# Four-node last ranges in the adjacency-matrix build of a four-layer graph network

### What is the reference?

```python
edge_index = jnp.stack([src, dst])
x = _layernorm(x + _L0_gnn_ref(x, W, attn_w, rel_emb, bias_w, src, dst, edge_type_40))   # attention over edges
x = _layernorm(x + _L1_gnn_ref(x, edge_index, W_l, W_r))                                 # mean over edges
x = _layernorm(x + _L2_gnn_ref(x, edge_index, edge_weight, ...))                         # three graph convolutions
x = _layernorm(x + _L3_gnn_ref(x, edge_index, edge_attr_64, ...))                        # filtered messages
# _L1: segment_sum(x[src], dst)              -> counts matrix  C[src, dst] = number of edges
# _L2: segment_sum(x[src] * w[:, None], dst) -> weights matrix W[src, dst] = sum of edge weights
dst = minimum(int(6250 * uniform ** 2), 49999)   # low node numbers have more edges
```

### What was edited?

The last window of a tile's reach is taken at half its width, four nodes of eight (196 columns), for the first 512 tiles (64 trips of the ring) and the last 392. There the matmul reads and writes the first four of every eight columns, so both operands become strided. VectorE still writes all 784 or 1,176 columns of a tile: `make_tiles` is only given the width in columns where it was given the number of windows. A tile whose destinations reach past its range, counted from the eight-node boundary of the tile before, now has to send the kernel to the path that builds all windows again; this is checked tile by tile with new VectorE operations on one partition of 1,568 values, in the block ahead of the build.

```diff
+NARROW_TRIPS = 64
+HALF = WN // 2
@@ check ahead of the build, VectorE
+                e.tensor_copy(runs[:, 1, :], base_tab[:, :])
+                e.drain()
+                e.scalar_tensor_tensor(out=runs[:, 1, :], in0=runs[:, 1, :], scalar=-float(WN), in1=runs[:, 0, :],
+                                       op0=ALU.mult, op1=ALU.add)
+                e.drain()
+                ahead = float(-2 * WN)
+                e.tensor_scalar(behind[0:1, 0:NARROW_TRIPS * RING], runs[:, 1, 0:NARROW_TRIPS * RING],
+                                ahead + (SPAN - 2) * WN + HALF, None, ALU.is_ge)
+                e.tensor_scalar(behind[0:1, NARROW_TRIPS * RING:WIDE_TRIPS * RING],
+                                runs[:, 1, NARROW_TRIPS * RING:WIDE_TRIPS * RING],
+                                ahead + (SPAN - 1) * WN, None, ALU.is_ge)
+                e.tensor_scalar(behind[0:1, WIDE_TRIPS * RING:NT], runs[:, 1, WIDE_TRIPS * RING:NT],
+                                ahead + (SPAN - 1) * WN + HALF, None, ALU.is_ge)
+                e.drain()
+                e.tensor_reduce(late[:, 1:2], behind[0:1, :], AX, ALU.max)
+                e.drain()
+                e.tensor_tensor(late[:, 0:1], late[:, 0:1], late[:, 1:2], ALU.max)
+                e.drain()
@@ one-hot matrices, VectorE
-                def make_tiles(i, spans):
+                def make_tiles(i, width):
...
-                            e.tensor_scalar(ring[:, at:at + spans * WC], iota_h[:, 0:spans * WC],
+                            e.tensor_scalar(ring[:, at:at + width], iota_h[:, 0:width],
                                             slot_at[:, bass.ds(t + k, 1)], None, ALU.is_equal).then_inc(s_made, 1)
...
-                    make_tiles(i, SPAN - 1)
+                    make_tiles(i, (SPAN - 1) * WC)
...
-                    make_tiles(i, SPAN)
+                    make_tiles(i, SPAN * WC)
@@ matmuls, TensorE
-                def add_tile(i, k, spans):
+                def add_tile(i, k, spans, last_wide):
...
                     for m in range(4):
                         for v in range(spans):
-                            ins = e.matmul(banks[:, bass.ds(to[v], 1), int(m > 0), 0:WC].rearrange("p a x -> p (a x)"),
-                                           lhsT=slots[:, k, m * P:(m + 1) * P],
-                                           rhs=slots[:, k, 4 * P + v * WC:4 * P + (v + 1) * WC],
+                            into_bank = banks[:, bass.ds(to[v], 1), int(m > 0), 0:WC]
+                            of_slot = slots[:, k, 4 * P + v * WC:4 * P + (v + 1) * WC]
+                            if v == spans - 1 and not last_wide:
+                                into_bank = into_bank.rearrange("p a (q n) -> p (a q) n", n=WN)[:, :, 0:HALF]
+                                of_slot = of_slot.rearrange("p (q n) -> p q n", n=WN)[:, :, 0:HALF]
+                            else:
+                                into_bank = into_bank.rearrange("p a x -> p (a x)")
+                            ins = e.matmul(into_bank, lhsT=slots[:, k, m * P:(m + 1) * P], rhs=of_slot,
                                            start=False, stop=False, skip_group_check=True)
...
-                for lo, hi, spans in ((0, WIDE_TRIPS, SPAN - 1), (WIDE_TRIPS, TRIPS, SPAN)):
+                for lo, hi, spans, last_wide in ((0, NARROW_TRIPS, SPAN - 1, False),
+                                                 (NARROW_TRIPS, WIDE_TRIPS, SPAN - 1, True),
+                                                 (WIDE_TRIPS, TRIPS, SPAN, False)):
```

More of the change, by code:

```diff
@@ L839, in _ @@
                 with e.Fori(0, NB) as b:
-                    make_tiles(b * 2 + PLACE_AT, SPAN - 1)
-                    make_tiles(b * 2 + (PLACE_AT + 1), SPAN - 1)
+                    make_tiles(b * 2 + PLACE_AT, (SPAN - 1) * WC)
+                    make_tiles(b * 2 + (PLACE_AT + 1), (SPAN - 1) * WC)
                     place_bucket(b)
@@ L906, in _ @@
                         for k in range(RING):
-                            add_tile(i, k, spans)
+                            add_tile(i, k, spans, last_wide)
                 e.wait_ge(s_gone, NW + 4)
```

### Where does the old version spend its time?

The page is one execution under the profiler, slowest core; times in us unless marked ns, Lnnn a source line. Parts: engine busy times, 40 slices in busy tenths (PEclk is TensorE's granted clock), DMA queues, the critical chain, the costliest instruction groups (busy, mean ns, idle before and its releaser), DMA issues. The chain is left out here.

```text
span 8737.4 us, 141891 instructions
## 1 busy us (share of the span) xinstructions
PE 7098.8 (81%) x36451; PEld 4292.8 (49%) x36452; DVE 3479.0 (40%) x5857; ACT 2532.5 (29%) x4139; POOL 5659.5 (65%) x5492
## 2 busy tenths in 40 slices
PE   1998888888888752388799999999997888888886
PEld 0554444444444422277644444444445565665554
DVE  4887777776444433455621000000003233322223
ACT  4012234556555531165400000000002322332232
POOL 4887888787777730021266766767666777777775
PEclk6999999999999975699999999999998999999998
DMA  4233344556556654354489999999993222222222
GB/s 121 62 104 116 133 160 172 183 207 242 194 208 224 219 176 151 115 175 151 153 306 334 331 337 324 350 338 331 342 325 103 77 77 76 77 77 76 76 77 66
DMA packets 565597, 1608.55 MB, mean 184 GB/s; under 512 B 115426, under 2 KB 313986, under 8 KB 521807
## 3 DMA queue, kind: packets, MB, share of 16 engines
q1 hardware_dynamic: 383332, 1239.32, 40.7%
q0 software_dynamic: 178752, 364.79, 13.6%
q10 hardware_dynamic: 3312, 1.94, 0.1%
HBM read 1122.61 MB, written 483.04 MB: 184 GB/s over the span
## 5 line engine op out<-in xcount | busy, mean ns | idle before, releaser
L895 PE MATMUL wide<-ring 128*128 128x392 bf16 x14112 | 2502.9, 339 | 504.6 <-DVE ring L823 257.0
L496 POOL DMA_INDIRECT z_got<-z_table,z_idx x1568 | 2102.2, 1341 | 595.1 <-issue 428.5
L895 PEld LDWEIGHTS wide<-ring 128*128 128x128 bf16 x14112 | 1408.3, 100 | 1599.0 <-issue 852.3
L1798 POOL DMA_INDIRECT sorted_recs<-dn_rec_in,type_f x1568 | 1528.2, 975 | 716.7 <-issue 444.5
L1889 POOL DMA_INDIRECT l_rows<-h_table,l_recs x1568 | 1583.2, 1010 | 520.4 <-issue 477.2
L1613 PE MATMUL wide<-stream,X 128*128 128x512 f32 (+1 forms) x2548 | 1047.2, 571 | 22.9 <-DVE X L1739 18.2
L371 PE MATMUL wide<-l_rows,l_onehot 128*128 128x128 f32 x3904 | 583.9, 311 | 375.7 <-DVE X L384 375.5
L1065 POOL TENSOR_TENSOR rows<-rows,rel 128x256 f32<-128x256 f32 x196 | 134.9, 689 | 1042.4 <-DMA rows<-z_edges 523.9
L1988 DVE TENSOR_TENSOR l_rows<-l_filters,l_rows 128x1024 f32<-128x1024 f32 x196 | 241.0, 1229 | 1351.9 <-DMA l_rows<-h_table,l_recs 1334.3
L1613 PEld LDWEIGHTS wide<-stream,X 128*128 128x128 f32 x2548 | 468.1, 191 | 568.2 <-issue 548.2
L371 PEld LDWEIGHTS wide<-l_rows,l_onehot 128*128 128x128 f32 x3904 | 534.5, 220 | 418.8 <-DVE X L384 418.7
(11 more groups left out here) (303 smaller groups left out, 6443.2 us busy)
## 6 DMA issues: line engine op xcount, KB each, us to landing
stream<-w_dense SPq DMA_DIRECT2D x252, 1792.0 KB, 9.0
stream<-c_dense SPq DMA_DIRECT2D x84, 1792.0 KB, 8.5
z_edges<-z_got POOLq DMA_DIRECT2D x196, 520.0 KB
rows<-z_edges SPq DMA_DIRECT2D x196, 520.0 KB
c_dense<-A SPq DMA_DIRECT2D x49, 1568.0 KB
w_dense<-A SPq DMA_DIRECT2D x49, 1568.0 KB
c_dense<-H SPq DMA_DIRECT2D x49, 1568.0 KB
w_dense<-H SPq DMA_DIRECT2D x49, 1568.0 KB
```

The costliest lines, as they stand in the source:

```text
L496: e.indirect_dma_start(out=z_got[:, s, t, :], out_offset=None, in_=z_table, in_offset=bass.IndirectOffsetOnAxis(ap=z_idx[:, s, t:t + 1], a ...
L895: ins = e.matmul(banks[:, bass.ds(to[v], 1), int(m > 0), 0:WC].rearrange("p a x -> p (a x)"), lhsT=slots[:, k, m * P:(m + 1) * P], rhs=slo ...
L1798: e.indirect_dma_start(out=sorted_recs, out_offset=bass.IndirectOffsetOnAxis(ap=pos_i[:, g * TILES + t:g * TILES + t + 1], axis=0), in_=re ...
```

### How long did it take before?

| What | Value |
| --- | --- |
| median time of 3 runs | 8725.04 us (8722.36 to 8737.37) |
| the profiled execution | 8739.11 us, span 8737.4 us |
| TensorE / VectorE / ScalarE / GpSimd busy in the span | 81% / 40% / 29% / 65% |
| build matmuls, L895, 128x392 | 14,112, first at 219.7 us, last at 3181.3 us |
| one build matmul, median | 329 ns (they overlap: 8 start in some 1.5 us) |
| gathers of GpSimd, L496 | 1,568, first at 83.9 us, last at 3147.4 us |
| one gather, shortest / median / mean | 942 / 1028 / 1341 ns |
| TensorE idle before L895 | 504.6 us, of it 257.0 for the ring (50 times), 93.6 for cleared windows (52 times) |
| one operation of 1x784 f32 in the check ahead of the build | 0.56 to 0.96 us, the last at 188.9 us |

### What did the forecast say?

The prediction had TensorE pace the build but GpSimd's gathers cap the gain: 55 us of slack, less 7 for the check, plus 2 for a quieter end, gives 50 us; 8675 us, range 8650 to 8705.

### What happened to the run time?

The kernel needs nearly the same time, 0.43% less.

The kernel takes 8691.93 us (median, 8687.53 to 8705.02) against 8734.24 us for the kernel before, timed beside it. The ratio is 0.9957 with a 95% interval of 0.9946 to 0.9968, some 38 us less (28 to 47 us). The profiled execution has a span of 8685.9 us.

The account below looks back on a forecast made before the run.

Parts of the forecast that it names:

- capped by GpSimd's gathers: End of the build: gathers beside TensorE end as late as before, so the next stage gains about 55 us at most.
- some 80 ns saved on each half matmul: Build, TensorE: 3,616 halved matmuls save 80 ns each, from 184 ns between full ones; some 290 us at most.
- The forecast's way to a slower kernel: Build: strided operands stream no faster, TensorE gains nothing, the check alone makes it 8732 us; slower 0.05.
- TensorE would end the build 120 to 180 us sooner: Build: what TensorE keeps of 290 us at most after VectorE and waits for ScalarE take some back.
- TensorE's busy share: Build: TensorE, busy 352 of 382 us early and 244 of 300 us late, sets the pace.
- VectorE would take the gain: First 320 tiles: VectorE still writes full windows, busy 331 of 382 us, so they gain little over 30 us.
- VectorE hold the ring: Tiles after the first 320: VectorE's placing of edges holds the ring; no separate size given.
- TensorE would wait more for ScalarE late: Late build: ScalarE's windows, 171 of 300 us busy, are waited for more; no size given for the wait.
- slack of 55 us: End of GpSimd's chain: last store issues at 3156.7 us, some 6 us to land, next stage at 3218.1 us.
- The check costs about 7 us: Ahead of the build: new check adds about 7 us, some five operations at doubled table times, delaying the gathers too.
- a quieter end returns 2: End of the build: landing beside fewer stores returns a few us of the 7.8 us wait, 2 in the sum.

### Why the number was right and its main step wrong

The forecast was some 50 us less: TensorE's matmuls done 120 to 180 us sooner, and the gain capped by GpSimd's gathers. Measured were some 38 us (28 to 47); that this lies near 50 is luck, since the cap did not set it.

The main cause of the 38 us: halving columns shortened TensorE's own work as planned, 78 ns for each of 3,616 matmuls (from 166 ns between starts to 88), 282 us in all, but only some 50 us of that shortened the build, because for most tiles the pace is set by register work in TensorE's instruction queue. Of these 50 us some 20 went again, ahead of the build and behind it, and the next stage started 30 us sooner; the rest of the 38 lies within the interval and the spread of the code behind the build.

- *Strided operands stream as fast for their columns, some 80 ns saved on each half matmul.* Right: 88 ns for 196 columns against 166 for 392. The forecast's way to a slower kernel, strided operands at half rate, did not come about.
- *TensorE would end the build 120 to 180 us sooner.* This is the step that failed: TensorE's last build matmul came 41 us sooner, and the build itself got 50 us shorter. The forecast took TensorE's busy share for what paces the tiles. In an unbroken run a tile of eight matmuls starts 1.33 us after the last, with full ranges and with half ones; only the gap behind its weight loads grew, from 0.22 to 0.45 us. When the changed kernel's register work was cut (about 0.1 us a tile with two ranges, 0.25 with three), the same tiles came 1.23 us apart, the first 320 took 449 us in place of 474 and the last 392 took 900 in place of 968. The queue's work was there before as well: the kernel before, with the same operations left out and no half ranges, took 0.9924 of its time, a larger gain than the whole change gave (0.9957). The Trainium skill (Advanced Engine Details and Errata, Sequencer Loop) says that an engine's sequencer pushes the engine's instructions into a queue and executes control instructions in its own microcode. The trace agrees, with register operations and waits some 93 to 151 ns apart while the array works off the matmuls issued ahead.
- *In the first 320 tiles VectorE would take the gain.* The forecast left these tiles a gain of little over 30 us; they gained nothing (474.0 us against 472.9), and VectorE was not the reason. It waited 40.2 us for TensorE between 260 and 680 us in the changed kernel, so it had room, and with less register work the stage sped up by 5% beside the same VectorE work between tiles. With that reduced register work, too, half ranges gained nothing over full ones (449.1 against 446.9 us).
- *Where the gain came from.* 21.8 us came from the 192 half-range tiles beside the placing of edges, where the forecast had VectorE hold the ring. There VectorE holds TensorE up for 3 to 5 us after every 16 tiles; in the first two tiles behind almost every such hold the mean granted clock was 0.50 to 0.71, the lower level of 1.2 GHz for part of the time, and matmuls take twice as long there, so that columns do count: the first tile after a hold took 2.58 us before and 1.74 us after (medians), and the 16 tiles 27.9 and 26.1 us (means). Behind these slow tiles, with register work done ahead, half-range tiles four and five even came 1.01 us apart (medians), four times 165 + 88 ns: there the columns set the pace. The other 33.5 us came from the last 392 tiles: the matmuls of a tile last 1.84 us in place of 2.16, so ScalarE gets a finished window 0.3 us sooner, and the 140-odd tiles that wait for a cleared window within a trip took 2.74 us on average in place of 2.92, some 26 us; tiles in a run gained 0.03 us each. That TensorE would wait more for ScalarE late came true (67.4 us before, 89.1 after, between 2200 and 3130 us). With full ranges put back in the first 512 tiles, the 22 us of the placing stage were lost and the rest stayed.
- *GpSimd's gathers would cap the gain at some 50 us,* since the next stage waits for them too. In the changed kernel they ended where they had (last gather at 3150.2 us, before 3147.4), but they did not set the end, and elsewhere they moved: the last gather of the other four kernels began between 3139.0 and 3166.7 us, and why stays open. In two runs where TensorE finished much earlier, the next stage began 12.9 us after their last store; by that the gathers of the changed kernel were done at 3176 us, and the next stage started at 3187.9 us, behind TensorE's chain. The forecast had put some 6 us there for the store to land, so its slack of 55 us was nearer 48. The cap is real and close: with TensorE's last matmul at 3017 us the next stage still started only at 3182 us. On one chip the kernel with fewer register operations and full ranges took 8682.0 us, with half ranges added 8703.5 us: TensorE was done 82 us sooner there, but the last gather began at 3163.3 us in place of 3139.0. The forecast's number thus came from a cap that did not bind, in place of a build that gained less than believed.
- *The check costs about 7 us, a quieter end returns 2.* The check's new operations run from 192.7 to 198.7 us, 6 us; the rest of the 9.1 us by which the build began later was there before them. The other half was wrong: the end lost time. The load that the rebuilding of the last window needs landed 20.9 us after its issue in place of 10.6, beside gathers that were still running, and from the last build matmul to the next stage it took 47.6 us in place of 36.8. Gathers alone do not explain it: the same load landed after 12.7 to 13.8 us in three other kernels that still gathered, and after 10.5 us in one that had finished. What cost the other 7 us stays open.

### What carries over to other kernels?

A busy TensorE is not yet the pacer: compare the starts of equal units of work, and if the gap behind the weight loads has register operations and waits in it, shorten those before the matmuls. When a matmul shrinks, ask whether the pitch of the tiles can follow; here the columns counted only where the clock was low or had just been, or where another engine waited for a tile to end. And look for the chain that ends next (here GpSimd's gathers, ready 11.5 us before the one that set the end), since it caps every further gain.

### What did the runs show of the hardware?

- A plain register operation of TensorE's queue is recorded with 32 or 36 ns, but the next one starts 93 to 97 ns after it, 124 ns after a combined one recorded with 46 ns, and 151 ns after a wait recorded with 51 ns (medians by kind); three plain ones fewer in a tile's records moved the last 392 tiles by 67 us.
- A matmul of 49 strided columns between full ones gives nothing over one of 196: the pair took 69 + 186 ns against 88 + 165 ns.
- Placing edges, tiles 512 to 1104, took 7.5 us longer in the changed kernel though its instructions there are the same; with full ranges put back in the first 512 tiles they took 1039.6 us, and with half ranges cut to 49 columns 1042.3 us. Only one trace of the kernel before (1032.7 us) stands against these, and why stays open.
